# Graph attention layer with residual and norm: score gathers at unit twelve, a first batch of thirteen units, spread x loads, other last batches and blocks

**Profiler page.** One profiled execution on the slowest core, in us unless ns is written; L12 is line 12 of the kernel. 1 busy time (PEld: TensorE's weight loads), 2 busy tenths in 40 slices (PEclk: granted clock), 3 DMA queues, 4 the chain that ended last, 5 costly groups with the idle time before them and its releaser, 6 DMA issues.

```text
span 825.1 us, 18757 instructions
## 1 busy us (share of the span) xinstructions
PE 695.4 (84%) x5460; PEld 604.7 (73%) x5460; DVE 723.8 (88%) x3692; ACT 572.9 (69%) x1484; POOL 537.4 (65%) x557
## 2 busy tenths in 40 slices
PE   6963426788988988998999999988998999999892
PEld 5953326677877877887887887877887887887671
DVE  3788434889989999999999999989999999998994
ACT  2222103268468878888888888878888888886678
POOL 3477457777777777777777777777777777760000
PEclk9998555896999999999999999999999999999997
DMA  8887739436567997988987987987997987972336
GB/s 265 272 239 219 197 75 280 121 81 185 150 183 207 253 233 200 257 240 215 250 239 221 251 245 211 253 211 216 250 241 213 250 250 207 257 193 79 95 116 196
DMA packets 246695, 171.54 MB, mean 208 GB/s; under 512 B 16691, under 2 KB 236208, under 8 KB 246560
## 3 DMA queue, kind: packets, MB, share of 16 engines
q1 hardware_dynamic: 228592, 130.66, 56.4%
q0 software_dynamic: 17424, 35.73, 17.7%
q10 hardware_dynamic: 576, 3.93, 1.3%
HBM read 117.88 MB, written 52.79 MB: 207 GB/s over the span
## 4 chain that ended last, share of the span: by engine, by line
POOL 31%; DVE 23%; PE 18%; issue 12%; DMA 9%; SPq 4%; ACT 3%; ACTq 0%; DVEq 0%; POOLq 0%
POOL src_rows L373 29%; PE y_bank L959 7%; PE y_bank L954 6%; DVE select L942 5%; DVE junk L792 4%; DVE bn L973 4%; SPq L367 4%; PE z_bank L774 2%; DVE match L823 2%; DMA rel_bc<-rel_rows 2%; DMA src_rows<-in_x,src_cols 2%; ACT x_ring L1028 2%; PE t_bank L759 2%; DVE x_ring L577 1%; PE row_bank L839 1%
## 5 line engine op out<-in xcount | busy, mean ns | idle before, releaser
L373 POOL DMA_INDIRECT src_rows<-in_x,src_cols x522 | 509.3, 976 | 159.3 <-issue 156.7
L959 PEld LDWEIGHTS y_bank<-zs_ring,select 128*128 128x128 f32 x2086 | 278.8, 194 | 71.1 <-issue 3.9
L1028 ACT ACTIVATE x_ring<-x_ring,shift,rstd 128x128 f32<-128x128 f32 x736 | 317.3, 486 | 0.6 <-DVE shift L1011 0.6
L959 PE MATMUL y_bank<-zs_ring,select 128*128 128x128 f32 x2086 | 279.2, 277 | 0.0
L954 PE MATMUL y_bank<-x_ring,ident 128*128 128x384 f32 x520 | 220.0, 505 | 24.5 <-DVE select L942 24.0
L973 DVE BATCH_NORM_STATS2 bn<-x_ring 128x6 f32<-128x128 f32 x780 | 218.4, 283 | 7.2 <-ACT x_ring L966 6.6
L792 DVE CUSTOM_DVE_ANT_0 junk<-x_ring,v_dst_row 128x128 bf16<-128x128 f32 x780 | 214.9, 279 | 1.6 <-issue 1.1
L942 DVE TENSOR_SCALAR select<-node_iota,rel_cols,w_cols 128x256 f32<-128x256 f32 x522 | 213.6, 409 | 1.3 <-PE y_bank L959 1.2
L966 ACT ACTIVATE x_ring<-y_bank 128x384 f32<-128x384 f32 x260 | 126.5, 487 | 114.3 <-PE y_bank L959 113.1
L774 PE MATMUL z_bank<-wn_v,src_t 128*128 128x129 f32 x1044 | 148.8, 289 | 1.4 <-ACT zs_ring L782 1.4
L774 PEld LDWEIGHTS z_bank<-wn_v,src_t 128*128 128x128 f32 x1044 | 137.1, 205 | 1.8 <-issue 1.6
(11 more groups left out here) (141 smaller groups left out, 316.0 us busy)
## 6 DMA issues: line engine op xcount, KB each, us to landing
x_ring<-in_x SPq DMA_DIRECT2D x130, 384.0 KB, 5.7
out<-x_ring SPq DMA_DIRECT2D x130, 384.0 KB, 4.6
rel_bc<-rel_rows SPq DMA_DIRECT2D x130, 128.0 KB
x_ring<-in_edge_attr SPq DMA_DIRECT2D x9, 960.0 KB, 5.6
src_rows<-in_x,src_cols POOLq DMA_INDIRECT x522
x_ring<-in_edge_attr ACTq DMA_DIRECT2D x4, 960.0 KB, 6.1
rows_ring<-window_rows SPq DMA_DIRECT2D x10, 48.4 KB
window_rows<-x_ring SPq DMA_DIRECT2D x2, 195.0 KB, 5.5
```

What stands on the lines that cost most here:

```text
L373: pool.indirect_dma_start(out=src_rows[:, u % GR, w, :], out_offset=None, in_=x[:, :], in_offset=bass.IndirectOffsetOnAxis(ap=src_cols[:, ...
L959: last = nc.tensor.matmul(bank[:, m * D:(m + 1) * D], select[:, u % 2, 2 * i + j, (m - j) * P:(m - j + 1) * P], zs_ring[:, u % ZR, 2 * i + ...
L1028: ins = nc.scalar.activation(tile, tile, ACT.Identity, scale=rstd[:, j % 2, at:at + 1], bias=shift[:, j % 2, at:at + 1])
```

**Old kernel.**

| what | value |
|---|---|
| time, median of 3 runs | 826.73 us (820.5 to 827.93) |
| profiled execution, its time and its span | 826.83 us, 825.1 us |
| busy: TensorE (matmul), VectorE, ScalarE, GpSimd | 84%, 88%, 69%, 65% of the span |
| 522 row gathers on GpSimd | 509.3 us busy, 976 ns each, 159.3 us idle before them, 156.7 of it issue |
| chain that ended last, largest line | row gathers on GpSimd, 29% of the span |
| moved by DMA | 171.54 MB, mean 208 GB/s |

**Task.**

```python
z_node = x @ Wn.T                      # 100000 nodes x 128
z_edge = edge_attr @ We.T              # 50000 edges x 64 -> 128
a_src, a_dst, a_e = split(Wa)
e = leaky_relu(z_node[src] @ a_src + z_node[dst] @ a_dst + z_edge @ a_e, 0.2)
m = segment_max(e, dst)
ex = exp(e - m[dst])
alpha = ex / segment_sum(ex, dst)[dst]
h = segment_sum(alpha[:, None] * z_node[src], dst)
out = layernorm(x + h)                 # dst is sorted
```

**Change tried.** The score gathers move from ahead of unit 8 to ahead of unit 12. The batches become 13, nine of 12, 4 and 6 units instead of 7, ten of 12 and 4; aggregation of all later units then runs 16 steps behind. The thirteen x loads of the rest of the ring, until now issued together at step 6, go out about two a step at steps 10 to 15. One edge chunk moves from VectorE's prologue to its steps (`VP` 5 to 4), and the first six x loads wait for the first source window gathers. The last blocks of the norm are 5, 3 and 3 units instead of one of 5, with three buffers for the norm's scale and shift; in the last block VectorE norms four of six tiles instead of two. For the last batch the final softmax steps come two steps later.

```diff
@@ -23,13 +23,15 @@
 RR = 3
 MR = 8
 B = 12
+FIRST = 13
 SUB = 6
 RB = 6
 XR = 29
 ZR = 16
 XS = 8
 LOADS = 3
-SCORES_AT = 8
+SCORES_AT = 12
+SPREAD = 6
 BIG = 1e38
 TINY = 1e-37
 FAR = 1 << 20
@@ -53,7 +55,7 @@
     CH = 30
     NCH = EP // CH
     VC = 9
-    VP = 5
+    VP = 4
     TC = NCH - VC
     Q = 4
     PAIR_BANKS = -(-CH // (2 * Q))
@@ -74,7 +76,7 @@
 
     batches = []
     at = 0
-    for size in [7] + [B] * 10 + [4]:
+    for size in [FIRST] + [B] * 9 + [4, 6]:
         batches.append(range(at, at + size))
         at += size
     assert at == NU
@@ -90,7 +92,12 @@
     for k, batch in enumerate(batches):
         for u in batch:
             AGG[u] = max(AGG.get(u - 1, -1) + 1, batch[-1] + 4)
-    blocks = [range(a, min(a + RB, NU)) for a in range(0, NU, RB)]
+    blocks = []
+    at = 0
+    for size in [RB] * 20 + [5, 3, 3]:
+        blocks.append(range(at, at + size))
+        at += size
+    assert at == NU
     block_of = {u: j for j, block in enumerate(blocks) for u in block}
     NORM = {}
     for block in blocks:
@@ -99,6 +106,7 @@
     STEPS = NORM[TAIL] + 2
     agg_at = {t: u for u, t in AGG.items()}
     norm_at = {t: u for u, t in NORM.items()}
+    COLS = {batch[-1] + (2 if k < len(batches) - 1 else 4): k for k, batch in enumerate(batches)}
     rows_from = {batch[-1] + 1: k for k, batch in enumerate(batches)}
     rstd_from = {AGG[block[-1]] + 2: j for j, block in enumerate(blocks)}
     assert all(AGG[u] - (u + 1) < ZR and NORM[u] + 2 + LOADS - u <= XR for u in range(TAIL))
@@ -223,12 +231,12 @@
         b_node = sb("b_node", [P, 2, SUB * UT])
         b_left = sb("b_left", [P, SUB * UT])
         b_three = sb("b_three", [P, 2, SUB * UT, 3], bf16)
-        b_edge = sb("b_edge", [P, B * UW])
-        ab_cols = sb("ab_cols", [P, B * UW])
-        w_cols = sb("w_cols", [P, 4, B * UW])
+        b_edge = sb("b_edge", [P, FIRST * UW])
+        ab_cols = sb("ab_cols", [P, FIRST * UW])
+        w_cols = sb("w_cols", [P, 4, FIRST * UW])
         select = sb("select", [P, 2, UW, 2 * P])
         junk = sb("junk", [P, UT, D], bf16)
-        R = B * UW
+        R = FIRST * UW
         rows_ring = sb("rows_ring", [R, 2, 2 * P + 2])
         pen = sb("pen", [R, P + 1])
         zt = sb("zt", [R, P])
...
@@ -403,6 +411,7 @@
             sp.dma_start(edge_rest[0:ER, :], edge[EP * P:E, :]).then_inc(edge_rest_in, 16)
             for c in range(2, VP):
                 load_edge(sp, c)
+            sp.wait_ge(src_win_in[0], 16 * NB)
             for u in range(PRELOAD):
                 load_x(sp, u)
             for c in range(VP, VP + 2):
@@ -651,8 +660,6 @@
 
             v.wait_ge(src_win_in[1], 16 * NB)
             nc.vector.tensor_copy(src_f[:, NB:2 * NB, :], src_1[:, :, :]).then_inc(src_f_ready, 1)
-            for part in range(2):
-                dve_edges(v, 4, part)
             v.wait_ge(dst_in[1], 16 * NB)
             chain(nc.vector.tensor_tensor(rel_1[:, :, :], dst_1[:, :, :], per_group(before_first[:, :], P), ALU.subtract))
             nc.vector.tensor_single_scalar(rel_sel[:, NB:2 * NB, :], rel_1[:, :, :], float(-P), op=ALU.add).then_inc(rel_ready, 1)
@@ -674,7 +681,9 @@
                                            in1=verdict[:, 1:2], op0=ALU.is_equal, op1=ALU.mult).then_inc(verdict_ready, 1)
 
         def v_norms(u):
-            return 2 if NORM[u] >= NU and u != TAIL else 0
+            if u == TAIL or NORM[u] < NU:
+                return 0
+            return 4 if u in blocks[-1] else 2
 
         def normed_by_v(u):
             return len([n for n in range(u + 1) if v_norms(n)])
@@ -731,7 +740,9 @@
                     for k in range(2):
                         load_rows(sp, k)
                     sp.wait_ge(edge_v_used, VC)
-                    for u in range(ROWS_AT_UNIT, XR):
+                if 0 <= t - (SCORES_AT - 2) < SPREAD:
+                    for u in range(ROWS_AT_UNIT + (t - SCORES_AT + 2) * (XR - ROWS_AT_UNIT) // SPREAD,
+                                   ROWS_AT_UNIT + (t - SCORES_AT + 3) * (XR - ROWS_AT_UNIT) // SPREAD):
                         load_x(sp, u)
                 if t - 3 in rows_from and rows_from[t - 3] + 2 < len(batches):
                     load_rows(sp, rows_from[t - 3] + 2)
...
@@ -1025,8 +1036,8 @@
                 act.wait_ge(y_sb, UG * u + groups(u))
             at = UT * (u - blocks[j][0]) + k
             tile = x_tiles(u, k).rearrange("p k d -> p (k d)")
-            ins = nc.scalar.activation(tile, tile, ACT.Identity, scale=rstd[:, j % 2, at:at + 1],
-                                       bias=shift[:, j % 2, at:at + 1])
+            ins = nc.scalar.activation(tile, tile, ACT.Identity, scale=rstd[:, j % 3, at:at + 1],
+                                       bias=shift[:, j % 3, at:at + 1])
             if k == tiles(u) - v_norms(u) - 1:
                 ins.then_inc(normed, 1)
 
...
@@ -1057,8 +1068,8 @@
                 if u is not None:
                     for i in range(groups(u)):
                         pe_agg(pe, u, i)
-                if t - 1 in rows_from:
-                    pe_softmax_cols(pe, rows_from[t - 1])
+                if t in COLS:
+                    pe_softmax_cols(pe, COLS[t])
 
         def fast_scalar(act):
             for t in range(STEPS):
@@ -1086,13 +1097,17 @@
 
         PLACES = 4 * UT
         ROWS_AT = [20, 21, 22, 27, 28, 29, 30, 31, 38, 39, 49, 50, 51]
+        LAST_ROWS_AT = ROWS_AT[:10] + [p + 2 * PLACES for p in ROWS_AT[10:]]
         RSTD_AT = [1, 2, 3, 12, 13, 14, 15]
 
         def fast_vector(v):
             def chains(t, at):
-                for ago in range(3):
-                    if t - ago in rows_from and at + ago * PLACES in ROWS_AT:
-                        dve_rows(v, rows_from[t - ago], ROWS_AT.index(at + ago * PLACES))
+                for ago in range(5):
+                    if t - ago in rows_from:
+                        k = rows_from[t - ago]
+                        places = ROWS_AT if k < len(batches) - 1 else LAST_ROWS_AT
+                        if at + ago * PLACES in places:
+                            dve_rows(v, k, places.index(at + ago * PLACES))
                 if t in rstd_from and at in RSTD_AT:
                     dve_rstd(v, rstd_from[t], RSTD_AT.index(at))
 
```

More of the change, by code:

```diff
@@ L254, in gnn_layer @@
         error = sb("error", [P, K])
-        rstd = sb("rstd", [P, 2, K])
-        shift = sb("shift", [P, 2, K])
+        rstd = sb("rstd", [P, 3, K])
+        shift = sb("shift", [P, 3, K])
         t_bank = [pb(f"t_bank{i}") for i in range(2)]
@@ L1003, in dve_rstd @@
                 v.wait_ge(finish_step, base + 4)
[L1004 to L1007, removed]
+                if j >= 3:
+                    v.wait_ge(normed, blocks[j - 3][-1] + 1)
+                    at_least(v, normed_v, normed_by_v(blocks[j - 3][-1]))
+                nc.vector.scalar_tensor_tensor(out=rstd[:, j % 3, 0:t], in0=error[:, 0:t], scalar=1.5, in1=root[:, 0:t],
                                                op0=ALU.add, op1=ALU.mult).then_inc(finish_step, 1)
@@ L1010, in dve_rstd @@
                 v.wait_ge(finish_step, base + 5)
-                nc.vector.scalar_tensor_tensor(out=shift[:, j % 2, 0:t], in0=mean2, scalar=-0.5,
-                                               in1=rstd[:, j % 2, 0:t], op0=ALU.mult, op1=ALU.mult).then_inc(rstd_ready, 1)
+                nc.vector.scalar_tensor_tensor(out=shift[:, j % 3, 0:t], in0=mean2, scalar=-0.5,
+                                               in1=rstd[:, j % 3, 0:t], op0=ALU.mult, op1=ALU.mult).then_inc(rstd_ready, 1)
         def act_root(act, j):
@@ L1038, in dve_norm @@
             tile = x_tiles(u, k).rearrange("p k d -> p (k d)")
-            ins = nc.vector.tensor_scalar(tile, tile, rstd[:, j % 2, at:at + 1], shift[:, j % 2, at:at + 1],
+            ins = nc.vector.tensor_scalar(tile, tile, rstd[:, j % 3, at:at + 1], shift[:, j % 3, at:at + 1],
                                           ALU.mult, ALU.add)
```

**Forecast.** GpSimd was taken to set the pace from about 108 to 740 us. From 826.7 us, 14 us off for the filled hole, 1 us off for an earlier start, 1 us added behind the last gather: 813 us, range 804 to 822.

**After the run.** The edit hardly moved the run time (-0.49%).

The changed kernel takes 820.54 us (median of 20 runs, 816.89 to 823.07), the kernel before 824.88 us (20 runs, 820.38 to 827.93). The ratio is 0.9951 with a 95% interval of [0.9933, 0.9968]: faster by half a per cent, where 813 us had been forecast. The forecast started from 826.7 us, the median of three runs of the kernel before. The profiled execution has a span of 820.1 us against 825.1 us.

The account below looks back on a forecast made before the run.

Parts of the forecast that it names:

- The hole of 15 us: GpSimd idles 15.30 us after 92.27 us until the edge scores land in DRAM; filling it saves 14 us.
- GpSimd sets the pace of the middle: From about 108 to 740 us GpSimd's gathers set the pace, about 5.0 us a unit; VectorE 97% busy, not ahead.
- the strongest way to a slower kernel: Mid-kernel x loads wait for stores one step before, VectorE becomes the pace: 843 us; slower by over 1%: 0.04.
- The fourth unit may wait a microsecond or two: In the hole, three of four units need only transposes TensorE does early; the fourth may wait a microsecond or two.
- What the prologue parts bought at the start: At the start, the moved edge chunk and held-back x loads may start GpSimd's stream about 1 us earlier.
- 16 row gathers, 20 us of work: With the score gathers at unit twelve, 16 row gathers, 20 us of work, are left to fill the hole.
- One more aggregation costs 4.4 us: Behind the last gather, the lag grows from 15 to 16 steps; one more aggregation costs about 4.4 us.
- The ending, forecast to win 3.6 us: In the tail, short last norm blocks save 1.6 us and the later last softmax perhaps 2 us.
- 1.6 us of closing norms: Short last blocks take four norm tiles of about 0.39 us off ScalarE's closing run, saving 1.6 us.
- the 2 us of softmax stalls: The last batch's softmax, two steps later, saves perhaps 2 us of stalls; VectorE idles 2.25 us from 740 to 760.
- the forecast of +1 us: Behind the last gather, the extra aggregation less the closing norms and softmax stalls: net +1 us.

Follow-up runs that it names:

- head alone: Kernel before with only score gathers at unit 12, first batch of 13, last batch of 10 and spread x loads: 814.9 us, ratio 0.9874.

**Why the prediction was wrong.**

**The main cause.** The forecast was 813 us, a gain of 14 us, nearly all from GpSimd's stream; the measured gain is 4.3 us (824.88 to 820.54 us). The hole of 15 us was closed, as forecast, but the row gathers that fill it took 7.8 us longer than in the trace of before, where at most 2 us had been allowed for: GpSimd waited 5.6 us in them for work that another part of the same change had delayed, and the gathers themselves ran 2.2 us longer. With the score gathers at unit 12, the first batch of 13 and the spread loads alone, and prologue and ending left as before, the kernel took 814.9 us beside 825.5 us, a gain of 10.6 us (ratio 0.9874, interval [0.9857, 0.989], against 0.9951 [0.9933, 0.9968] for the whole change), so the other parts took 6.3 us back. The chief one is the edge chunk moved from VectorE's prologue into its steps: with it alone put back the ratio was 0.9876 [0.9843, 0.9908], nearly all of the difference, and with both prologue parts undone 0.9911 [0.9885, 0.9936], about half of it. How the rest divides among ending, last batches and prologue is not settled; these ratios come from several chips. The traces, cut along GpSimd's stream by the starts of its gathers, show where it went:

| stretch, us | before | whole change | edge chunk back in the prologue | both prologue parts undone | head alone |
|---|---|---|---|---|---|
| start to the last gather of unit 7 | 92.27 | 90.72 | 93.86 | 91.72 | 93.04 |
| to GpSimd's next issue | 16.25 | 1.25 | 1.25 | 1.25 | 1.25 |
| row gathers of units 8 to 11 | 20.15 | 27.95 | 22.98 | 22.70 | 22.30 |
| score gathers | 7.49 | 7.82 | 7.83 | 7.94 | 7.82 |
| unit 12 to the last gather | 602.18 | 603.48 | 604.24 | 603.91 | 602.31 |
| last gather to the end | 86.76 | 88.88 | 87.24 | 87.18 | 86.68 |
| span | 825.1 | 820.1 | 817.4 | 814.7 | 813.4 |

**GpSimd sets the pace of the middle: right.** From unit 12 to the last gather the two kernels take 602.18 and 603.48 us. VectorE was forecast as the strongest way to a slower kernel, pushed by x loads that wait for stores one step before; in the changed kernel VectorE, 98% busy from 300 to 400 us, waits for no x load from unit 12 to the last gather.

**"The fourth unit may wait a microsecond or two": wrong, and the largest miss.** Four units of row gathers were to fill the hole. It was read from the trace of before that TensorE stands before VectorE's split of the first six units' dots into bf16 parts (until 105.26 us), and that three of the four need nothing behind it; that much held. What was not followed is that the change itself moves that split. The edge chunk taken out of VectorE's prologue comes back in its steps, at 4.3 us for product and sum, ahead of the split, and by SyncE's queue it also made a load that VectorE needs there come 2.7 us later. The split came at 111.73 instead of 104.98 us, and GpSimd waited 5.88 us instead of the usual 0.30 us. With the chunk put back alone that wait was gone, and the 16 gathers took 22.98 us. What the prologue parts bought at the start was forecast as about 1 us, and was 1.0 us at unit 7 (3.1 us beside the kernel with the chunk alone put back); at unit 12 both parts together cost a net 4.1 us (127.74 against 123.61 us). With both undone the kernel took 817.63 us beside 820.64 us for the whole change on the same chip, where the intervals still overlap.

**"16 row gathers, 20 us of work": too small.** They took 20.15 us at 116 us into the span, but 22.3 to 23.0 us at 92 to 118 us, even where nothing waits. The gathers themselves are longer there: one that starts while VectorE multiplies an edge chunk ends 0.8 us after the product and takes 1.77 to 2.90 us instead of 0.94 us. The figure was taken from the right kind of instruction at the wrong place. In the changed kernel the longer gathers cost 2.2 us; with 0.3 us in the score gathers and 1.3 us later on (0.8 us in a second execution) that makes 3.8 us. The sum of all terms, the hole, the wait, these three and the earlier start, is -15.0 + 5.6 + 2.2 + 0.3 + 1.3 - 1.55 = -7.1 us at the last gather, where -15 us was forecast.

**"One more aggregation costs 4.4 us": no run shows it.** Aggregation adds a unit into x, and ScalarE's eviction copies the result out of PSUM. With a lag of 15 steps instead of 16 the kernel took 820.37 us (0.9923), and from the last gather to the last eviction 73.48 us against 73.46 us. The 4.4 us was an average over 69.5 us and about 15.5 units. ScalarE's timeline of before has 17 units in that stretch, so 4.1 us each, and the average contained stalls: in the traces the evictions of two units in a row lie 3.1 us apart where they follow fastest. In the one trace of the shorter lag two units take 7.35 and 6.47 us, in stretches in which TensorE's granted clock was about 0.7, and there the step saved was lost.

**The ending, forecast to win 3.6 us: wrong.** With norm blocks, closing norms and last softmax as before, the rest of the change unaltered, the kernel took 820.18 us (0.9916 [0.9897, 0.9934]), and the tail was 86.72 us against 88.88 and 89.52 us in two executions of the whole change. Of the forecast 1.6 us of closing norms 1.5 us were saved on ScalarE, but the last two stores took 1.31 us longer to issue behind them, and of the 2 us of softmax stalls nothing is seen in the time. Most of the longer tail is a fall of TensorE's granted clock in one execution (1.7 us), and in the other the aggregations stand 2.2 us further behind GpSimd's last gather; kernels with this ending and without a fall have tails of 87.24 and 87.18 us, so it cost about 0.5 us instead of winning 3.6 us. That the tail came out 2.1 us longer, near the forecast of +1 us, is luck: neither the 4.4 us of the extra aggregation nor the 3.6 us of the ending shows in a run, and the two cancel.

**The forecast as a whole.** The hole, the pace and the direction held. The sum failed because the change was treated as one lever with two small extras, while one of the extras, the moved chunk, acted on the path that the lever depends on, and because the gathers were priced where nothing disturbed them.

**What to carry to other kernels.**

When a hole in the pacing engine's stream is to be filled with other work, follow every wait of that work, and ask of each other part of the same change whether it delays the engine that ends the wait. Work moved out of a prologue is not gone: see what stands in its old place (here 3.39 us of waiting for a gather) and what it stands in front of at its new one. Take a duration from rows with the same neighbours, and run the lever alone before adding small parts.

**What the runs showed of the hardware.**

A row gather stretches beside VectorE's product of an edge chunk, which reads two operands from SBUF. GpSimd's timeline in the changed kernel, beside the products at 62.76, 98.54 and 104.59 us shown above:

```profile
63.47 2.25 POOL L381 DMA_INDIRECT src_rows<-in_x,src_cols  x1 [0.30 <-issue]
...
99.53 1.98 POOL L381 DMA_INDIRECT src_rows<-in_x,src_cols  x1 [0.30 <-issue]
...
105.78 1.77 POOL L381 DMA_INDIRECT src_rows<-in_x,src_cols  x1 [0.30 <-issue]
```

Each ends 0.81 or 0.82 us after the product's end (65.72 against 64.91, 101.51 against 100.69, 107.55 against 106.74 us), where 0.94 us is the usual length: as if the gather did most of its work only when the product is over. Beside the sum of the same chunk, which reads one operand, a gather keeps its length: 0.94 us at 101.81 us, where the sum runs from 100.72 to 102.87 us. The Trainium skill, "SBUF — State Buffer", section "Who interferes with whom", says that a VectorE instruction with two SBUF inputs contends with a GpSimd instruction that reads SBUF. The trace agrees, with 1.77 to 2.25 us against 0.94 us; the same section infers that such a product leaves the descriptors of a DMA issued by GpSimd alone, and there these rows decide otherwise for gathers.

TensorE's granted clock falls for some microseconds in the tail. Busy time by stretch in the kernel before:

```profile
750.00:755.00 5.00, 3.55 (x49) 3.10 (x49) 4.86 (x26) 4.59 (x13) 0.00 (x0) 1.00 0.24 79
755.00:760.00 5.00, 5.00 (x24) 4.11 (x23) 2.95 (x15) 0.57 (x2) 0.00 (x0) 0.66 0.26 84
```

In the stretch before the fall TensorE was busy 3.55 of 5 us; in the second execution of the changed kernel it was busy 3.13 of 5 us from 755 to 760 us, and no fall followed. Full speed is 2.4 GHz and the lower level 1.2 GHz, so 0.66 is a mean of both. The kernel before has two such falls, the one with a lag of 15 steps two, the changed kernel one in one execution and none in the other, the changed kernel with the old norm blocks and last softmax none. Two units' evictions took 10.05 us in the changed kernel's execution with the fall and 8.38 us in the one without, so single tails differ by 1.7 us or more for this alone.
